# Two more tables looked up by matmul in the first two chunks of a recommendation tower, and four lookups placed ahead among the products

**Profile.** One profiled execution on the slowest core, in us unless ns is written; L12 is line 12 of the kernel. 1 busy time (PEld: TensorE's weight loads), 2 busy tenths in 40 slices (PEclk: granted clock), 3 DMA queues, 4 the chain that ended last, 5 costly groups with the idle time before them and its releaser, 6 DMA issues.

```text
span 370.8 us, 14362 instructions
## 1 busy us (share of the span) xinstructions
PE 336.0 (91%) x6276; PEld 312.1 (84%) x6276; DVE 253.0 (68%) x743; ACT 173.2 (47%) x292; POOL 251.6 (68%) x267
## 2 busy tenths in 40 slices
PE   3767559978999999999999999999999999999697
PEld 2766549977889998899889988999889998999685
DVE  5999835887269953898179944997189846981132
ACT  6755232644436553554345552555345442655314
POOL 5777777777777777777777777777777777740020
PEclk9999988998999999999999999999999999999999
DMA  7866632663226522552216522542235422620130
GB/s 206 229 178 173 187 107 54 208 188 90 67 59 211 141 62 69 188 141 79 71 53 225 136 54 68 203 129 80 74 120 167 125 63 59 213 62 4 77 109 0
DMA packets 35066, 43.86 MB, mean 118 GB/s; under 512 B 16934, under 2 KB 27064, under 8 KB 35004
## 3 DMA queue, kind: packets, MB, share of 16 engines
q1 hardware_dynamic: 22636, 25.07, 21.0%
q0 software_dynamic: 8320, 16.92, 17.6%
q10 hardware_dynamic: 4048, 0.97, 1.2%
HBM read 32.39 MB, written 10.53 MB: 116 GB/s over the span
## 4 chain that ended last, share of the span: by engine, by line
PE 76%; POOL 8%; issue 6%; DMA 4%; ACT 2%; SPq 2%; DVE 1%; ACTq 0%
PE Fps L639 32%; PE Gps L662 15%; PE Lps L682 9%; POOL X L353 8%; PE Fps L649 6%; PE Mps L695 4%; PE Lps L677 4%; PE Mps L700 2%; SPq L258 2%; PE Gps L801 1%; DMA Z<-late 1%; PE Mps L708 1%; DMA wraw<-in_w_pairs_dram 1%; DMA wraw<-in_w_dram 1%; DMA X<-in_tbl_dram,idx 1%
## 5 line engine op out<-in xcount | busy, mean ns | idle before, releaser
L353 POOL DMA_INDIRECT X<-in_tbl_dram,idx x256 | 248.4, 970 | 79.7 <-issue 76.5
L524 DVE TENSOR_SCALAR onehot<-lidx,rows 125x256 fp32r<-125x256 f16 x640 | 200.6, 387 | 17.3 <-PE Fps L639 14.9
L639 PE MATMUL Fps<-onehot,tbl 125*128 125x256 f32 x1280 | 177.3, 293 | 11.9 <-ACT XT L380 7.0
L639 PEld LDWEIGHTS Fps<-onehot,tbl 125*128 125x128 f32 x1280 | 162.0, 195 | 17.6 <-ACT XT L380 8.2
L373 ACT ACTIVATE XT<-Fps 128x256 f32<-128x256 f32 x80 | 53.5, 713 | 60.6 <-PE Fps L639 59.7
L662 PE MATMUL Gps<-XT 128*32 128x27 f32 x4096 | 56.5, 197 | 7.5 <-issue 6.0
L662 PEld LDWEIGHTS Gps<-XT 128*32 128x32 f32 x4096 | 46.9, 111 | 18.6 <-issue 8.4
L380 ACT ACTIVATE XT<-Fps 128x512 f32<-128x512 f32 x64 | 47.8, 747 | 5.0 <-PE Fps L649 5.0
L395 ACT ACTIVATE late<-Gps 128x432 f32<-128x432 f32 x32 | 30.4, 949 | 36.0 <-PE Gps L662 35.7
L649 PE MATMUL Fps<-ident,X 128*128 128x128 f32 x256 | 38.9, 274 | 7.4 <-DMA X<-in_tbl_dram,idx 5.6
L555 DVE TENSOR_TENSOR H1R<-late,H1R 128x256 fp32r<-128x256 f32 x32 | 13.7, 428 | 44.3 <-ACT late L407 41.9
(11 more groups left out here) (61 smaller groups left out, 137.2 us busy)
## 6 DMA issues: line engine op xcount, KB each, us to landing
Z<-late SPq DMA_DIRECT2D x8, 864.0 KB
late<-in_lookup_tables_dram SPq DMA_DIRECT2D x10, 448.0 KB
X<-in_tbl_dram,idx POOLq DMA_INDIRECT x256
Z<-late SPq DMA_DIRECT2D x8, 416.0 KB
lidx<-ids_dram SPq DMA_DIRECT2D x7, 384.0 KB, 4.2
lidx<-ids_dram SPq DMA_DIRECT2D x7, 256.0 KB, 3.3
late<-Z SPq DMA_DIRECT2D x60, 29.2 KB
D<-in_dense_dram SPq DMA_DIRECT2D x8, 128.0 KB
```

The source lines that it names most:

```text
L353: pool.indirect_dma_start(X[:, i % XGROUPS, n, :], None, a[f"tbl_{GATHERED[s]}"], bass.IndirectOffsetOnAxis(idx[:, c * TILES + h, s:s + 1], 0)
L524: last = dve.tensor_scalar(onehot[u % ONEHOTS][:, k, :], lidx[0:VP, u, :], rows[:, k:k + 1], None, ALU.is_equal)
L639: last = pe.matmul(Fps[:, fill_bank(fill), 0:CHUNK], tbl[:, u, part, k, :], onehot[u % ONEHOTS][:, k, :], start=(k == 0 and part == 0), st ...
```

**Starting point.**

- time, median of 3 (lowest to highest): 372.2 us (370.37 to 373.75)
- profiled execution: its time, its span: 372.62 us, 370.8 us
- busy over the span: PE, DVE, POOL, ACT: 336.0, 253.0, 251.6, 173.2 us
- PE busy from 0 to 30, 30 to 50, 50 to 70 us: 18.25, 12.33, 17.01 us
- PE busy from 80 to 100 us: 16.74 us
- PE busy in 100:140, 140:180, 180:220, 220:260, 260:300, 300:340: 39.67, 38.72, 39.40, 39.82, 39.30, 39.89 us
- granted clock in 50:70 and 80:100: 0.83, 0.91; 1.00 from 100 on
- first L682 on the chain in the last chunk (layer 1): 334.41 us
- a piece of products among lookups (64 of L662): 0.76 us
- eight one-hot slices (L524) and one table remainder (L530), chunk 0: 2.63 and 1.27 us
- 40 warming matmuls near the end (L801): 4.93 us from 354.71

**Reference program.**

```python
e = stack([tbl_s[ids[:, s]] for s in range(26)], axis=1)        # 2048 x 26 x 128
combined = concatenate([dense[:, None, :], e], axis=1)          # 27 features of 128
inter = einsum('bfd,bgd->bfg', combined, combined)              # pairs f < g: 351
z = concatenate([dense, inter[:, iu, ju], dense], axis=1)       # 2048 x 607
h = relu(z @ W_top1 + b_top1)                                   # 512
h = relu(h @ W_top2 + b_top2)                                   # 256
y = h @ W_top3                                                  # 2048 x 1
```

**Modification.** Tables 19 and 21 are looked up by matmul in chunks 0 and 1 (their high parts and remainders lie in W2 and H1R, which are free until layer 1) and gathered from chunk 2 on, so that chunks 0 and 1 have 28 gathers each. In chunk 0 ScalarE takes each partition's first row number off the indices, and the one-hot compares with a constant in place of a value per partition. The transposes move behind later lookups. From chunk 2 on the fills go around four banks (the fourth is a bank of layer 1), and four lookups of the next chunk stand among the products; in chunk 1 it is six, three of them in banks of the layers. In chunk 0 the pieces of products alternate with the lookups of chunk 1. W2 is loaded and split during layer 1 of chunk 0, and the pairs of chunk 0 are packed behind the loads of W1. The warming matmuls go from 40 to 26.

```diff
--- before.py
+++ after.py
...
 LOOKUPS = [0, 1, 3, 4, 6, 9, 10, 13, 15, 16]
 U = len(LOOKUPS)
+EXTRA = [19, 21]
+FIRST_CHUNKS = 2
+UA = U + len(EXTRA)
 VOCAB, VK = 1000, 8
...
 KH = VK // HALVES
-LIDX_GROUPS = [(0, 6), (6, U)]
+LIDX_GROUPS = [(0, 6), (6, UA)]
 LAST = CHUNKS - 1
 STAGES = 3
-GATHERED = [s for s in range(SPARSE) if s not in LOOKUPS]
+GATHERED = [s for s in range(SPARSE) if s not in LOOKUPS + EXTRA] + EXTRA
...
-TRANSPOSES_AFTER = {2: (0, 0), 3: (0, 1), 4: (0, 2), 5: (0, 3), 6: (1, 0), 7: (1, 1), 8: (1, 2), 9: (1, 3)}
+FEATURE_SLOT = list(range(U)) + [DENSE + 1 + GATHERED.index(s) for s in EXTRA]
+AHEAD = 4
+AHEAD_IN_1 = 6
...
+SPARE = {3: "L0", 4: "L1", 5: "M"}
...
+def order(c):
+    if c == 0:
+        return list(range(UA))
+    if c < FIRST_CHUNKS:
+        return [0, 1, 2, 3] + list(range(U, UA)) + list(range(4, U))
+    return list(range(U))
+def ahead(c):
+    return AHEAD_IN_1 if c == 1 else AHEAD
+TRANSPOSES = {0: {4: [(0, 0)], 5: [(0, 1)], 6: [(0, 2)], 7: [(0, 3)], 8: [(1, 0)], 9: [(1, 1)], 10: [(1, 2)], 11: [(1, 3)]},
+              1: {6: [(0, 0)], 7: [(0, 1)], 8: [(0, 2)], 9: [(0, 3), (1, 0)], 10: [(1, 1), (1, 2)], 11: [(1, 3)]},
+              2: {4: [(0, 0)], 5: [(0, 1)], 6: [(0, 2)], 7: [(0, 3), (1, 0)], 8: [(1, 1), (1, 2)], 9: [(1, 3)]}}
+def transposes_after(c, p):
+    return TRANSPOSES[min(c, 2)].get(p, [])
+def group_members(c, t):
+    return [s for s in TGROUPS[t] if c >= FIRST_CHUNKS or GATHERED[s] not in EXTRA]
 FILLS = []
-for _u in range(U):
-    FILLS.append(("lookup", _u))
-    if _u in TRANSPOSES_AFTER:
-        FILLS.append(TRANSPOSES_AFTER[_u])
-NF = len(FILLS)
...
-AHEAD = 2
+for _c in range(CHUNKS):
+    _turn = 0
+    for _p in range(len(order(_c))):
+        for _fill in [("lookup", _p)] + transposes_after(_c, _p):
+            if _c == 1 and _fill[0] == "lookup" and _p in SPARE:
+                FILLS.append((_c, _fill, SPARE[_p]))
+            elif _c < FIRST_CHUNKS:
+                FILLS.append((_c, _fill, _turn % FBANKS))
+                _turn += 1
+            else:
+                FILLS.append((_c, _fill, (0, 1, 2, "L0")[_turn % (FBANKS + 1)]))
+                _turn += 1
+PLACE = {(c, fill): i for i, (c, fill, bank) in enumerate(FILLS)}
+FILLED_BY = [sum(c <= _c for c, fill, bank in FILLS) for _c in range(CHUNKS)]
+LOOKUPS_BEFORE = [sum(len(order(c)) for c in range(_c)) for _c in range(CHUNKS)]
+assert NG == 4 * NT and not any(n % ONEHOTS for n in LOOKUPS_BEFORE)
...
-WARMING = 40
+WARMING = 26
...
+        def table(u):
+            if u < U:
+                return tbl[:, u, :, :, :]
+            place = W2 if u == U else H1R
+            return place[0:VP, :, :, :].rearrange("p a k n -> p a (k n)").rearrange("p a (k d) -> p a k d", d=D)
...
-        def fill_bank(fill):
-            return FILLS.index(fill) % FBANKS
+        def rows_in_ring(i):
+            return sum(len(group_members(n // (TILES * NT), n % NT)) for n in range(i % XGROUPS, i + 1, XGROUPS))
+        def fill_bank(c, fill):
+            bank = FILLS[PLACE[c, fill]][2]
+            return Mps[:, :] if bank == "M" else Lps[:, int(bank[1]), :] if bank in ("L0", "L1") else Fps[:, bank, :]
...
             sp.wait_ge(w_lo, 1)
             sp.dma_start(wraw[0:KR, :], a["w1_pairs"][:, 0:2 * N1]).then_inc(wraw_landed[1], 16)
-            pack(0)
             sp.wait_ge(w_lo, 2)
             sp.dma_start(wraw[0:KR, 0:N1], a["w1_pairs"][:, 2 * N1:]).then_inc(wraw_landed[2], 16)
+            pack(0)
             load_indices(2, 0)
             sp.wait_ge(w_lo, 3)
...
-                        for n, s in enumerate(TGROUPS[t]):
+                        for n, s in enumerate(group_members(c, t)):
...
-            def lookup_out(c, u):
-                fill = ("lookup", u)
-                act.wait_ge(looked_up, looked_up_by(c, u, HALVES - 1))
-                act.activation(features[:, :, u], Fps[:, fill_bank(fill), 0:CHUNK], ACT.Copy
+            def lookup_out(c, p):
+                act.wait_ge(looked_up, looked_up_by(c, p, HALVES - 1))
+                act.activation(features[:, :, FEATURE_SLOT[order(c)[p]]], fill_bank(c, ("lookup", p))[:, 0:CHUNK], ACT.Copy
                                ).then_inc(features_out, 1)
...
                 us, place = spread_place(o)
                 act.wait_ge(ids_spread, o + 1)
-                act.activation(lidx[:, us[0]:us[-1] + 1, :], place.rearrange("p (u b) -> p u b", b=CHUNK), ACT.Copy
-                               ).then_inc(first_lidx_ready, 1)
+                act.activation(lidx[0:VP, us[0]:us[-1] + 1, :], place[0:VP, :].rearrange("p (u b) -> p u b", b=CHUNK),
+                               ACT.Identity, bias=minus_first_row[:, 0:1]).then_inc(first_lidx_ready, 1)
...
-            for u in range(U):
-                if u + 2 < U:
-                    table_hi(u + 2)
-                lookup_out(0, u)
-                if u in TRANSPOSES_AFTER:
-                    transpose_out(0, *TRANSPOSES_AFTER[u])
+            for p in range(UA):
+                if p + 2 < UA:
+                    table_hi(p + 2)
+                lookup_out(0, p)
+                for group in transposes_after(0, p):
+                    transpose_out(0, *group)
             act.wait_ge(w1d_summed, 1)
             weights_hi(0, W1D[:, 0, :], wraw[:, 0:N1])
-            for r in range(ROUNDS):
-                products_to_sbuf(0, r)
+            products_to_sbuf(0, 0)
+            products_to_sbuf(0, 1)
+            weights_hi(1, W1[:, 0, 0:2, :], wraw[0:KR, :].rearrange("p (k n) -> p k n", k=2))
+            products_to_sbuf(0, 2)
+            products_to_sbuf(0, 3)
             act.wait_ge(small_landed, 16)
             for c in range(1, CHUNKS):
-                dense_out(c)
-                for u in range(U):
-                    lookup_out(c, u)
-                    if u in TRANSPOSES_AFTER:
-                        transpose_out(c, *TRANSPOSES_AFTER[u])
-                    if u == 4:
+                for p in range(len(order(c))):
+                    lookup_out(c, p)
+                    if p == (AHEAD_IN_1 if c == 1 else AHEAD - 1):
+                        dense_out(c)
+                    for group in transposes_after(c, p):
+                        transpose_out(c, *group)
+                    if p == 4 + (c == 1) * 3:
                         last_k_tile_back(c - 1, (0, 1))
-                    if u == 5:
+                    if p == 5 + (c == 1) * 3:
                         last_k_tile_back(c - 1, (2, 3))
-                    if c == 1 and u == 2:
-                        weights_hi(1, W1[:, 0, 0:2, :], wraw[0:KR, :].rearrange("p (k n) -> p k n", k=2))
-                    if c == 1 and u == 6:
+                    if c == 1 and p == 6:
                         weights_hi(2, W1[:, 0, 2, :], wraw[0:KR, 0:N1])
-                    if c == 1 and u == 8:
-                        weights_hi(3, W2[:, 0, :, :], wraw[:, :].rearrange("p (k n) -> p k n", k=NB1))
                 layer1_hi(c - 1, 0)
...
                 products_to_sbuf(c, 0)
+                if c == 1:
+                    weights_hi(3, W2[:, 0, :, :], wraw[:, :].rearrange("p (k n) -> p k n", k=NB1))
                 layer1_hi(c - 1, 2)
                 layer1_whole(c - 1, 2)
...
         @block.vector
         def _(dve):
-            def one_hot(c, u):
+            def one_hot(c, p):
+                u = order(c)[p]
                 if c:
...
                     dve.wait_ge(first_lidx_ready, u // 2 + 1)
+                place = onehot[p % ONEHOTS]
                 for half in range(HALVES):
-                    if u >= ONEHOTS:
-                        dve.wait_ge(looked_up, looked_up_by(c, u - ONEHOTS, half))
+                    if p >= ONEHOTS:
+                        dve.wait_ge(looked_up, looked_up_by(c, p - ONEHOTS, half))
                     elif c:
-                        former = [n for n in range(U) if n % ONEHOTS == u][-1]
-                        dve.wait_ge(looked_up, looked_up_by(c - 1, former, half))
+                        dve.wait_ge(looked_up, looked_up_by(c - 1, len(order(c - 1)) - ONEHOTS + p, half))
                     for k in range(half * KH, (half + 1) * KH):
-                        last = dve.tensor_scalar(onehot[u % ONEHOTS][:, k, :], lidx[0:VP, u, :], rows[:, k:k + 1], None,
+                        last = dve.tensor_scalar(place[:, k, :], lidx[0:VP, u, :], rows[:, k:k + 1] if c else float(k), None,
                                                  ALU.is_equal)
...
             dve.tensor_copy(first_ids16, first_ids32).then_inc(first_ids_ready, 1)
-            dve.wait_ge(rows_ready, 1)
-            for u in range(U):
-                one_hot(0, u)
-                table_lo(u)
+            dve.wait_ge(rows_ready, 2)
+            for p in range(UA):
+                one_hot(0, p)
+                table_lo(p)
+            one_hot(1, 0)
+            one_hot(1, 1)
             dense_parts(0)
             dve.wait_ge(wraw_landed[0], 16)
```

(129 more changed lines are left out.)

42 lines of the change are left out of this document (21 added, 21 removed).

**After the run.** New time over old: 0.9849, so faster.

The kernel takes 367.92 us (median of 20 runs, 365.51 to 371.36) where the kernel before takes 373.24 us in the same comparison (20 runs): ratio 0.9849, 95% interval 0.9823 to 0.9875, so 1.5% faster. The profiled execution took 366.09 us, with a span of 364.3 us at a granted clock of 1.000; in 19 of the 20 runs the mean granted clock was 0.982 to 0.994.

A forecast was written before the change was run, and what follows sets the result against it. TensorE was taken to bound the kernel from chunk 2 on; its savings of 9 + 5 = 14 us were capped by GpSimd's gathers at 12, fewer warming matmuls gave up to 1.7, taken as 11 in all: 361 us, range 356 to 367.

The forecast's parts named there:

- a chunk from the second on gains 1 us: After layer 1 of chunk 0: alternating products and evictions beside the fourth lookup save about 1 us a chunk, 5 us together.
- The one for the products: Products of each chunk: two pieces in a row took 2.00 us, a piece between lookups 0.76; none in a row any more.
- The one for the waits at a chunk's start: Chunk starts: evictions that held TensorE for 0.3 to 1.5 us fall beside the fourth lookup.
- first products 2.7 us earlier: Chunk 0: with four gathers fewer and rounds of 3.1 us, the first products start at 44.5 us instead of 47.21.
- layer 1 of chunk 0 at 80 us: Layer 1 of chunk 0 starts at about 80 us instead of 88.69, 8 to 9 us earlier.
- The cap by GpSimd: End of the kernel: 248 gathers end near 318 us, so the last layer 1 starts at most 12 us earlier.
- the direction: Whole kernel: faster with chance 0.91, within 1% with 0.05, slower with 0.04.
- the length of VectorE's rounds: Chunk 0: a VectorE round of one-hot with constant compare and table remainder takes 3.1 us.
- W2 leaves the path: Before layer 1 of chunk 0: W2, through the one staging buffer, no longer holds that start; part of 8 to 9 us.
- the 14 warming matmuls: Warming matmuls: 14 fewer of them give up to 1.7 us.

**Why the prediction was wrong, and right in its direction.**

**The main cause.** The kernel got 5.3 us faster (373.24 to 367.92) because eight gathers fewer let layer 1 of chunk 0 start earlier, at 82.73 us instead of 88.69 in the two profiles. With the two extra tables taken out of the changed kernel and all the rest kept, layer 1 started at 92.34 and the kernel took 375.51 us, 7.6 us more. Behind this point next to nothing was won: the rest of the span took 282.1 us before and 281.0 to 282.1 us in the changed kernel and its variants. The forecast had counted 5 us and up to 1.7 us at the end there.

**Step that failed: a chunk from the second on gains 1 us.** The forecast counted 5 us for the four lookups ahead and for products that no longer stand in a row. The five passes from layer 1 of chunk 1 to layer 1 of chunk 6 went from 204.29 to 203.66 us in all, and with this part undone the kernel took 368.40 us, in passes of 40.57 us against 40.73. Both prices were too high. The one for the products was taken from one chunk in which two pieces in a row took 2.00 us; in another chunk they took 1.76, as much as two alternating ones of 0.89, and all products of the five passes took 36.08 us before and 36.63 after. The one for the waits at a chunk's start was put at 0.3 to 1.5 us a chunk; the trace before has two of them in the five passes, of 0.66 and 0.42 us, and TensorE's whole idle time there was 2.88 us, so that 5 us of waiting were not there to remove. (TensorE was busy 39.3 to 39.9 us of every 40 us before only in five of the six stretches; in the sixth it was 38.72.) The change brought that idle time down to 0.04 us, but TensorE was then busy for 203.62 us with the same matmuls, before 201.41.

A part of that busy time is a wait for VectorE, whose 64 compares now run for 20.0 us on end: with one slice in eight left out three passes fell to 39.8 to 40.2 us, and TensorE's busy time with them. Another rose to 41.0 with ScalarE waiting for the store of the pairs. The same wait, 6.42 us of store in the chain, stands in the first pass of the changed kernel, which took 42.05 us against 41.43 before:

```profile
107.39 6.42 DMA Z<-late
113.91 0.76 ACTq L323
114.70 0.77 ACTq L323
115.52 0.69 ACT XT L438
```

**Step that failed: first products 2.7 us earlier.** The VectorE rounds came out as forecast: a round of one-hot and remainder took 2.87 us (forecast 3.1), the constant compare 1.81 us for eight slices, and the last remainder was done at 41.35 us. From there the products would have begun near 44.3 us, an estimate from the 2.98 us that lay between the start of the twelfth lookup and the products; the forecast was 44.5. But the forecast let the gathers come and land as before. Before, a round of 3.75 us held three gathers of 1.25 us and each subtraction began with a gather; with rounds of 2.87 us there are two gathers to a round, 1.03 and 1.23 us long with 0.30 between. The 26th gather, for which the twelfth lookup had to wait, was issued at 38.06 us, the 26th before at 35.44, and it landed 5.12 us after its issue. So four gathers less in chunk 0 bought 0.35 us in this profile, and in two others with the same code for the first two chunks nothing at all: there the products began at 48.92 and 49.18 us, where they had begun at 47.21 before. Making the compare slower, or the remainder an operation with one input, moved the gathers from one collision to another (28th at 42.54 and 43.62 us, 40.93 to 42.91 without these edits), and the kernel stayed at 367.69 and 368.08 us. That VectorE delays gathers is shown by the durations; that without it the kernel would be faster is not shown, as no variant got rid of it.

The Trainium skill, page "SBUF — State Buffer", section "Who interferes with whom", says that a VectorE operation with two inputs in SBUF contends with a GpSimd instruction that reads SBUF. This case agrees where a gather begins within the subtraction (1.23 and 1.30 us, against 0.94 beside the compare by value), but before the change gathers that began together with a subtraction took 0.94 to 0.95 us. The Trainium skill says in the same section that in VectorE's modes that use both ports whichever engine issues second is blocked until the first is done. No trace here names the mode; gathers of 3.01 and 2.67 us beside closely packed compares with a constant would fit it, while most gathers beside such compares took 1.02 or 1.03 us.

**Step that missed by its size: layer 1 of chunk 0 at 80 us.** It started at 82.73 in the profile at full clock. The wait for it was ended by the last gather of chunk 1, as the forecast had it. Eight gathers of 1.25 us are 10 us, but this last gather was issued at 77.44 us, only 6.8 us before the last one of the kernel before (84.25): the gathers were 3.0 us late by the end of chunk 0 and 3.3 us by now. It then took 4.44 us to land, about 1.8 us more than the last one before. W2 counted for little: TensorE had waited 0.52 us for it in one profile before, and not at all in the profile of a kernel with the same first two chunks. In the other variants with the extra tables layer 1 began at 84.9 to 86.2 us; in each of the four TensorE had waited 2.9 to 5.0 us for a gather before the twelfth lookup, and the granted clock then fell to 0.50 for some us in three of them and to 0.59 in the fourth.

**The cap by GpSimd**, at most 12 us of gain because 248 gathers would end near 318 us, was never reached: from 125 to 330 us TensorE waits for no gather in the profile after. GpSimd itself ran without a pause, with 0.30 us between gathers throughout, and issued the last one at 322.00 us; layer 1 of the last pass began at 328.44.

**What held:** the direction, the length of VectorE's rounds, and that W2 leaves the path. Of the up to 1.7 us for the 14 warming matmuls at most 0.5 us came: the way of the last pairs through DRAM ended the wait there instead.

**What to carry to other kernels.**

Before counting a gain for a reordered stage, add up the idle time that its bounding engine has there: TensorE had 2.9 us in five passes of 41 us, and 5 us were counted on. Taking that idle time away did not shorten the passes by as much either, as the wait moved to VectorE and showed up as busy time of TensorE. A price read at one place is to be checked at a second one. A transfer engine that runs without a pause from the start (here GpSimd, 1.25 us a gather) sets when the first stages end, and the way to shorten them is to give it fewer items: eight gathers fewer were worth 7.6 us here, in an order that let them be used. A faster operation on VectorE is to be priced together with what it does to GpSimd beside it.

**What was not expected of the hardware.**

- A compare of 125x256 fp16 with a value per partition came every 0.313 us (64 in 20.0 us), with a constant every 0.226 us (8 in 1.81 us). A multiplication of 125x1024 fp32 with a column took 0.79 us on average, the subtraction of two tensors of that size 1.21 us in the changed kernel.
- VectorE and GpSimd fall into step: three gathers to a round of 3.75 us before, two to a round of 2.87 us after.
- Gathers landed 4.0 to 6.0 us after their issue when loads of indices and weights had just been issued. In the kernel before, the 28th gather, issued at 37.94 us while the indices were being loaded, landed after about 3.6 us, and the 32nd, behind these loads, after 2.74. What of it comes from the loads was not tried.
- TensorE's granted clock differed between profiles at the same place: after 2.51 us of waiting for a gather it stayed at 1.00, and after waits of 2.93, 3.28, 3.60 and 5.00 us it fell, to 0.50 to 0.59 in some stretch of 4 us.
